# A sequential attention scan, with 128x128 block-diagonal weights stored as 128x32 and multiplied on four 32x32 tiles

## The diff under test

The block-diagonal matrices are stored as 128 partitions x 32 columns, with only the four blocks. Each product with them is issued as four, one per batch, whose weights, moving rows and output rows are all on that batch's 32 partitions (`by_batch`). The score outputs shrink from 128 to 32 columns, so Ein, Eold, D0 and the copies of Apart and Asb do too, and the mask is 128x32. The keys sblk and the coefficients Ct are stored as two halves of 32 rows per batch on 128 partitions, and a product with them is two, added in PSUM. Ct is made by one VectorE transpose of 32x32 blocks, straight from X, and no longer by TensorE and a copy. Some waits of TensorE get a `hold`, a semaphore increment of its own between the wait and the product. The diff, cut to its core:

```diff
-        sblk = [sb(f"sblk{i}", [W, P]) for i in range(2)]
-        Ct = sb("Ct", [W, 2, P])
+        sblk = [sb(f"sblk{i}", [P, CH, S]) for i in range(2)]
+        Ct = sb("Ct", [P, 2, CH, S])
...
-        Eold = [sb(f"Eold{i}", [P, P]) for i in range(2)]
-        shift_mask = [sb(f"shift_mask{i}", [P, P]) for i in range(2)]
-        Ein = [sb(f"Ein{i}", [P, P]) for i in range(2)]
+        Eold = [sb(f"Eold{i}", [P, S]) for i in range(2)]
+        shift_mask = sb("shift_mask", [P, S])
+        mask_old0, mask_in = sb("mask_old0", [P, S]), sb("mask_in", [P, S])
+        Ein = [sb(f"Ein{i}", [P, S]) for i in range(2)]
         Dn = sb("Dn", [P, S])
-        D0 = sb("D0", [P, P])
+        D0 = sb("D0", [P, S])
...
-                for r in range(2):
-                    last = pool.tensor_tensor(shift_mask[r][:].rearrange("p (b i) -> p b i", b=B),
-                                              mask_old[r].rearrange("p (b i) -> p b i", b=B),
-                                              Rz[:, 0:S].unsqueeze(1).to_broadcast([P, B, S]), ALU.add)
-                last.then_inc(masks_ready, 1)
-
-            pool.wait_ge(ld_init, 16 * 5)
-            pool.wait_ge(s0_ready, NG * B + 1)
+                pool.tensor_tensor(shift_mask[:], mask_old0[:], Rz[:, 0:S], ALU.add).then_inc(masks_ready, 1)
...
+            def by_batch(o, l, r, start=True, stop=True):
+
+                for b in range(B):
+                    own = slice(S * b, S * (b + 1))
+                    last = mm(o[own], l[own], r[own], start=start, stop=stop)
+                return last
...
+                    last = by_batch(ps_v[:, half * P:(half + 1) * P], Ct[:, p, h, :], init[:, h, half * P:(half + 1) * P],
+                                    start=(h == 0), stop=(h == CH - 1))
...
-            def every(a):
-
-                return a.unsqueeze(1).to_broadcast([P, B, S])
-
             def weigh(k, weights, rows_, start, stop):
 
-                b_sum = mm(ps_nb[k % 2][:, 0:GX + 1], weights, rows_[:, 0:GX + 1], start=start, stop=stop)
-                a_sum = mm(ps_na[k % 2][:, 0:P].rearrange("p (b i) -> p b i", b=B), weights, every(rows_[:, 0:S]),
-                           start=start, stop=stop)
+                b_sum = by_batch(ps_nb[k % 2][:, 0:GX + 1], weights, rows_[:, 0:GX + 1], start=start, stop=stop)
+                a_sum = by_batch(ps_na[k % 2][:, 0:S], weights, rows_[:, 0:S], start=start, stop=stop)
                 if stop:
                     b_sum.then_inc(b_psum, 1)
                     a_sum.then_inc(a_psum, 1)
 
             def const_part(k, part):
 
-                mm(ps_nb[k % 2][:, 0:GX + 1], ident, part[:, AB:ALEN], stop=False)
-                mm(ps_na[k % 2][:, 0:P], ident, part[:, AG:AG + P], stop=False)
+                by_batch(ps_nb[k % 2][:, 0:GX + 1], const("step"), part[:, AB:ALEN], stop=False)
+                by_batch(ps_na[k % 2][:, 0:S], const("step"), part[:, AG:AG + S], stop=False)
 
             def sweep(t0, k, nb, slot):
 
                 if k >= 2:
                     pe.wait_ge(x_done, t0 + k)
-                    pe.wait_ge(e_done, t0 + k)
+                    hold(pe, "pe", e_done, t0 + k)
                     if k == 2:
                         pe.wait_ge(a_kept, nb)
-                        pe.wait_ge(b_kept, nb)
+                        hold(pe, "pe", b_kept, nb)
                     const_part(k, Asb)
                 else:
                     if k == 1:
+                        pe.wait_ge(x_done, t0 + 1)
+                        hold(pe, "pe", e_done, t0 + 1)
                         const_part(1, Apart)
                     weigh(k, Eold[1][:], R[slot], False, k == 0)
                 if k >= 1:
                     pe.wait_ge(x_done, t0 + k + 1)
-                    pe.wait_ge(e_done, t0 + k + 1)
+                    hold(pe, "pe", e_done, t0 + k + 1)
                     weigh(k, Ein[(k + 1) % 2][:], X[(k + 1) % 2], False, True)
...
-                mm(out_all, Ct[:, slot, :], sblk[q][:], start=False).then_inc(done_all, 1)
-                for b in range(B):
-                    last = mm(out_own[S * b:S * (b + 1), :], Ct[:, slot, S * b:S * (b + 1)],
-                              sblk[q][:, S * b:S * (b + 1)], start=False)
-                last.then_inc(done_own, 1)
+                for out_, done_ in ((out_all, done_all), (out_own, done_own)):
+                    for h in range(CH):
+                        last = by_batch(out_, Ct[:, slot, h, :], sblk[q][:, h, :], start=False, stop=(h == CH - 1))
+                    last.then_inc(done_, 1)
 
             def prep_old0_shift(nb):
-                pe.wait_ge(masks_ready, nb)
-                mm(ps_old, ident, shift_mask[0][:], stop=False)
-                mm(ps_old0n, ident, Rz[:, 0:S], stop=False)
+                hold(pe, "pe", masks_ready, nb)
+                by_batch(ps_old, const("step"), shift_mask[:], stop=False)
+                by_batch(ps_old0n, const("step"), Rz[:, 0:S], stop=False)
 
             def prep_old0(nb, q, slot):
                 key_scores(0, nb, q, slot, ps_old, ps_old0n, old0_all, old0_psum)
 
             def prep_const(nb, slot, part):
 
-                o = ps_a[:, AG:AG + P]
-                oe = o.rearrange("p (b i) -> p b i", b=B)
+                o = ps_a[:, AG:AG + S]
                 if part == 0:
                     pe.wait_ge(zero_ready, nb)
                     pe.wait_ge(e0_ready, nb)
-                    pe.wait_ge(r0_ready, nb)
-                    mm(o, ident, const("mask_in"), stop=False)
-                    mm(oe, D0[:], every(Rz[:, 0:S]), start=False, stop=False)
+                    hold(pe, "pe", r0_ready, nb)
+                    by_batch(o, const("step"), mask_in[:], stop=False)
+                    by_batch(o, D0[:], Rz[:, 0:S], start=False, stop=False)
                 elif part == 1:
-                    mm(oe, Eold[0][:], every(R[slot][:, 0:S]), start=False)
+                    by_batch(o, Eold[0][:], R[slot][:, 0:S], start=False)
                 else:
                     o = ps_a[:, AB:AB + GX + 1]
-                    mm(o, D0[:], Rz[:], stop=False)
-                    mm(o, Eold[0][:], R[slot][:], start=False).then_inc(const_psum, 1)
+                    by_batch(o, D0[:], Rz[:], stop=False)
+                    by_batch(o, Eold[0][:], R[slot][:], start=False).then_inc(const_psum, 1)
...
-                pe.wait_ge(apart_ready, nb)
-                mm(ps_old, ident, shift_mask[1][:], stop=False)
-                mm(ps_old1n, ident, Rz[:, 0:S], stop=False)
+                hold(pe, "pe", apart_ready, nb)
+                by_batch(ps_old, const("step"), Rz[:, 0:S], stop=False)
+                by_batch(ps_old1n, const("step"), Rz[:, 0:S], stop=False)
                 hold(pe, "pe", ct_ready, nb)
                 key_scores(1, nb, p, 1 - p, ps_old, ps_old1n, old1_psum, old1n_psum)
                 const_part(0, Apart)
-                hold(pe, "pe", r1_ready, nb)
-                pe.wait_ge(e1_ready, nb)
+                pe.wait_ge(r1_ready, nb)
+                hold(pe, "pe", e1_ready, nb)
...
-                hold(pe, "pe", x_done, pe.snap(extra) + (n - 1) * FIXED + 1)
-                hold(pe, "pe", e_done, pe.snap(extra) + (n - 1) * FIXED + 1)
-                pe.transpose(ps_ct, X[1][:, S:S + W], ident).then_inc(ct_psum, 1)
...
-                act.activation(D0[:], ident, ACT.Copy, scale=w0).then_inc(zero_ready, 1)
+                act.activation(D0[:], const("step"), ACT.Copy, scale=w0).then_inc(zero_ready, 1)
...
-                act.activation(Ein[k % 2][:], ps_na[k % 2][:, 0:P], ACT.Exp, scale=rz).then_inc(e_done, 1)
+                act.activation(Ein[k % 2][:], ps_na[k % 2][:, 0:S], ACT.Exp, scale=rz).then_inc(e_done, 1)
...
-                        act.copy(Asb[:, AG:AG + P], ps_na0[:, 0:P]).then_inc(a_kept, 1)
+                        act.copy(Asb[:, AG:AG + S], ps_na0[:, 0:S]).then_inc(a_kept, 1)
...
+                v.transpose(Ct[:, p, :, :].rearrange("c h i -> c (h i)"), X[1][:, S:GX]).then_inc(ct_ready, 1)
                 v.tensor_copy(R[p][:, S:GX], X[1][:, S:GX]).then_inc(c_saved, 1)
-                v.wait_ge(ct_psum, nb)
-                v.tensor_copy(Ct[:, p, :], ps_ct).then_inc(ct_ready, 1)
```

More of the change, by code:

```diff
@@ L45 @@
 COL_1 = GX
-AG, AB, AZ = 0, P, P + GX
+CH = W // S
+AG, AB, AZ = 0, S, S + GX
 ALEN = AZ + 1
@@ L61 @@
 _at = 0
-for _name, _n in (("ident", P), ("same", P), ("mask_old0", P), ("mask_old1", P), ("mask_in", P), ("step", S),
+for _name, _n in (("ident", P), ("same", P), ("mask_old0", P), ("mask_in", P), ("step", S),
                   ("one", 1), ("earlier", P), ("batch_before", P), ("any_batch", P),
-                  ("coef01", 2 * W), ("coefT01", 2 * P), ("em8", E), ("keep", NT),
+                  ("coef01", 2 * W), ("em8", E), ("keep", NT),
                   ("row_index", P), ("token_row", NT), ("neg_half", 1), ("eps", 1)):
@@ L100, in build @@
         ps_old0n = ps_misc[:, 96:96 + S]
-        ps_ct = ps_misc[0:W, 128:256]
         ps_flag = ps_z[0:1, 64:65]
```

(93 more changed lines are left out.)

## The program it belongs to

```python
def step(buf, q_i):                       # buf: (B, 64, D), the last 64 values
    ki = concat([buf, zeros((B, 1, D))], axis=1)
    scores = einsum('bwd,d->bw', q_i[:, None, :] * ki, w2_w) + w2_b[0]
    alpha = softmax(scores, axis=1)
    v_i = einsum('bwd,bw->bd', ki, alpha)
    return concat([buf[:, 1:, :], v_i[:, None, :]], axis=1), v_i
q = x @ wq_w + wq_b                       # x: (4, 2048, 256)
_, vs = scan(step, x[:, :64, :], q[:, 64:, :])
v = concat([x[:, :64, :], vs], axis=1)
a = layer_norm(tanh(v) * x + x) * ln_g + ln_b
x = layernorm(x + a)
# mixture of experts: 8 experts, top 2, capacity 2048, 256 -> 1024 -> 256, relu
x = layernorm(x + moe(x))
```

## The kernel as it stood

| what | value |
|---|---|
| time, median of 3 runs | 2208.18 us (2207.95 to 2208.55) |
| span of the profiled execution | 2208.7 us |
| TensorE matmul busy over the span | 1821.9 us, 82% |
| VectorE, ScalarE, GpSimd busy | 1112.9 us, 687.4 us, 709.2 us |
| scan stretch 150 to 700 us: TensorE, VectorE, ScalarE busy | 515.17, 292.91, 179.00 us of 550 |
| granted TensorE clock in that stretch | 0.96 |
| Ein activations (one per sweep) | 508, mean 367 ns |
| one block of the scan (transposes at 600.20 and 615.06 us) | 14.86 us |
| weight loads of 128x128, mean in 500 to 700 us | 188 to 192 ns |

### One profiled run, no edit

The page is one execution under the profiler, slowest core; times in us unless marked ns, Lnnn a source line. Parts: engine busy times, 40 slices in busy tenths (PEclk is TensorE's granted clock), DMA queues, the critical chain, the costliest instruction groups (busy, mean ns, idle before and its releaser), DMA issues.

```text
span 2208.7 us, 45619 instructions
## 1 busy us (share of the span) xinstructions
PE 1821.9 (82%) x14445; PEld 1609.9 (73%) x14445; DVE 1112.9 (50%) x3570; ACT 687.4 (31%) x1681; POOL 709.2 (32%) x1039
## 2 busy tenths in 40 slices
PE   5688899999999999999747899899999999992000
PEld 5577788888888888888635798898889898992000
DVE  2234455555555555555478534443444444334665
ACT  2422233333333333333200344333433344340000
POOL 1122233333333333333301412322132213105786
PEclk9878899999999999999968999999999999996555
DMA  5400000000000000000000121212121221104444
GB/s 125 135 20 9 0 9 9 9 9 9 9 9 9 9 9 9 0 9 9 11 9 10 49 70 56 78 49 87 39 78 48 78 86 41 46 29 155 136 124 128
DMA packets 81158, 100.36 MB, mean 45 GB/s; under 512 B 16561, under 2 KB 70578, under 8 KB 80946
## 3 DMA queue, kind: packets, MB, share of 16 engines
q1 hardware_dynamic: 68786, 65.68, 9.5%
q0 software_dynamic: 12288, 33.57, 5.3%
HBM read 65.67 MB, written 33.56 MB: 45 GB/s over the span
## 4 chain that ended last, share of the span: by engine, by line
PE 59%; issue 18%; POOL 10%; DVE 8%; ACT 3%; DMA 1%; ACTq 0%; POOLq 0%; DVEq 0%; SPq 0%
PE bank L492 58%; POOL wbuf L470 5%; POOL shift_mask L396 2%; DVE h_low L1278 2%; POOL rstd L372 2%; ACT h_high L959 1%; DVE stat L1027 1%; ACT Apart L879 1%; PE bank L783 1%; DVE Asb L1048 1%; ACT arena L843 1%; DVE w_low L1266 1%; DVE mv L1029 1%; POOL vare L370 1%; DVE col L1044 1%
## 5 line engine op out<-in xcount | busy, mean ns | idle before, releaser
L964 ACT ACTIVATE arena<-bank,b1T 128x512 f32<-128x512 f32 x256 | 176.5, 689 | 553.5 <-PE bank L492 553.5
L884 ACT ACTIVATE Ein<-bank,col 128x128 f32<-128x128 f32 x508 | 186.6, 367 | 517.2 <-PE bank L492 471.0
L1278 DVE TENSOR_TENSOR h_low<-arena,h_high 128x512 fp32r<-128x512 f32 x256 | 198.5, 787 | 250.8 <-ACT h_high L959 250.8
L492 PE MATMUL bank<-w_high,h_high 128*128 128x256 f32 x1024 | 296.4, 289 | 23.2 <-DVE h_low L1278 15.3
L445 POOL DMA_INDIRECT stage<-x_rows,slot_token x128 | 137.7, 1076 | 518.7 <-PE bank L783 388.0
L492 PE MATMUL bank<-w_low,h_high 128*128 128x256 f32 x1024 | 291.7, 285 | 0.0
L492 PE MATMUL bank<-w_high,h_low 128*128 128x256 f32 x1024 | 291.4, 285 | 0.0
L492 PE MATMUL bank<-X,Ein 128*128 128x97 f32 x1784 | 277.7, 279 | 1.8 <-ACT Ein L884 1.4
L492 PE MATMUL bank<-Asb,cst 128*128 128x97 f32 (+1 forms) x1536 | 261.2, 293 | 0.0
L492 PEld LDWEIGHTS bank<-X,Ein 128*128 128x128 f32 x1784 | 240.1, 196 | 3.3 <-DVE X L1046 3.1
L492 PEld LDWEIGHTS bank<-Asb,cst 128*128 128x128 f32 x1536 | 203.7, 193 | 28.0 <-issue 13.4
(11 more groups left out here) (172 smaller groups left out, 3107.7 us busy)
## 6 DMA issues: line engine op xcount, KB each, us to landing
wbuf<-in_L_ffn_w SPq DMA_DIRECT2D x16, 1024.0 KB, 8.7
expert_out<-orow SPq DMA_DIRECT2D x32, 512.0 KB, 2.9
stage<-in_L_attn_feature SPq DMA_DIRECT2D x64, 128.0 KB, 2.5
x_rows<-xs SPq DMA_DIRECT2D x16, 512.0 KB
out<-stage SPq DMA_DIRECT2D x64, 128.0 KB, 2.6
xs<-x_rows SPq DMA_DIRECT2D x8, 512.0 KB, 9.0
stage<-x_rows,slot_token POOLq DMA_INDIRECT x128, 2.9
wbuf<-expert_out,slot_get POOLq DMA_INDIRECT x128, 2.9
```

The source lines that it names most:

```text
L492: return pe.matmul(o, l, r, start=start, stop=stop, **kw)
L884: act.activation(Ein[k % 2][:], ps_na[k % 2][:, 0:P], ACT.Exp, scale=rz).then_inc(e_done, 1)
L964: act.activation(h_raw[:, m, :], ps_h[m % len(ps_h)][:], ACT.Relu, bias=b1T[:, bass.ds(e, 1), m:m + 1].rearrange("p o m -> p (o m)")).then ...
L1278: v.tensor_tensor(h_low[:, m, :], h_raw[:, m, :], h_high[:, m, :].bitcast(F32), ALU.subtract).then_inc(h_ready, 1)
```

## Forecast, written ahead of the run

With TensorE no longer the queue, the scan's loop of 1.25 us was to remain; 1.6 us per block from sweeps plus 0.8 at the seam, 2.4 us in 62 blocks minus small losses, 130 us off: 2065 us, range 1970 to 2200.

## On the chip

Change in run time: +15.8%.

The changed kernel took 2559.8 us (2553.89 to 2573.45, four runs) against 2208.06 us for the kernel before; the ratio is 1.158 with an interval of 1.155 to 1.161. The forecast was 2065 us. All of the loss lies in the scan: it ended at about 1080 us and now ends at about 1430, while 700 us of the experts hold 659.40 us of TensorE work before (from 1200 us) and 660.85 us after (from 1560 us). Inside the scan TensorE was idle for 45 of 920 us before (160 to 1080 us) and for 467 of 1264 us now (166 to 1430 us).

What follows compares the result with a forecast made beforehand.

Steps and rivals of the forecast that it cites:

- the sum of TensorE's time: Scan sweep: 32 small records cost 0.4 to 0.6 us of TensorE instead of 0.88, so TensorE stops being the queue.
- The strongest way to slower: Scan: small products dispatched at 0.04 us a record, 1.28 us per sweep instead of 0.88, 508 times; about 2335 us.
- The loop latency: Scan sweep, load through reciprocal and Ein to next load: stays at 1.25 us, hardly less than 1.27.
- side work: VectorE's other work, up to 1.3 us in two of the sweeps; puts the mean sweep at 1.4 instead of 1.63 us.
- The holds: New hold between TensorE's wait and the product in the loop: costs about 0.12 us, from 0.20 of issue behind two holds.
- The clock: A lower granted clock, with TensorE less busy, would give back about half of the gain.
- The seam: Between scan blocks: TensorE's transpose and its copy go, key scores, Apart and Eold shrink; saves about 0.8 us per block.

## Review

### Why the prediction was wrong

**The main cause of the slowdown, 352 us, is that TensorE's loop in the scan no longer stays on the chip.** Four small products in place of most wide ones took the code of a pass of that loop (two blocks of the scan) from 162 to 534 products, by an estimate from four trace records per product some 700 and 2,200 instructions. The changed kernel fetched 353 instruction packets of 16 KB, the one before 51, and TensorE's matmuls stood idle on "issue" (nothing in the trace that they wait for) for 410 us of the changed scan (150 to 1400 us), against 11 us of the scan before (150 to 1079 us). TensorE's idle time in the scan grew by 422 us, while its busy time fell by 77. With only the constant products put back to wide ones (414 products) the packets of the scan vanished and the kernel took 2241.5 us instead of 2559.8. That same kernel with its loop merely written out over four blocks instead of two, no product changed, got the packets back and took 2459.6 us. The 318 us between the first two can be walked in three steps: the changed kernel with four blocks per pass, so half the jumps back, took 2507.5 us in one run (52 less); with the constant products wide as well, 2459.6 (48 less); back at two blocks per pass, 2241.5 (218 less). How much of the loss the code's length makes in the changed kernel itself, with all its products small, no run shows alone: the two runs with small products and shorter loops, 2412.2 and 2260.6 us, still fetched packets and left parts of the computation out.

The Trainium skill, page "Runtime: NRT & Kernel Launch", section "Instruction fetch mechanics", says that TensorE's instruction memory is 128 KiB, 2,048 instructions, refilled in blocks of 16 KiB, and that a taken branch to a target outside the window waits for a fetch. The runs agree on the packet size (5.78 MB in 353 packets) and on the wait at a jump back: the kernel before, with its loop written out to an estimated 3,500 instructions, stood 4.22 us at one. The same section calls crossing a 16 KiB boundary mostly hidden. In the changed kernel it was not: TensorE stopped for 2.50 us between the twelfth and the thirteenth load of one group, and a packet moved in that gap. And the loop probably has to be shorter than 2,048 instructions: by my estimate 1,700 instructions brought no packets, 1,850 brought them, and 1,650 brought them in some passes and not in others, so this estimate alone does not place the limit.

**The step that failed** was the sum of TensorE's time. The prediction took the pace of a burst of sixteen small weight loads as the pace of the whole scan, priced a sweep at 0.4 to 0.6 us of TensorE, and concluded that TensorE stops being the queue. As a burst that is right at the full clock: 16 loads with their matmuls took 0.29 us, 18 ns for each pair, so the 32 of a sweep cost 0.58 us. At half the clock they took 0.44 us, 27 ns each, and the mean clock of this scan was 0.66. The Trainium skill, page "TensorEngine Tiling (Array Packing)", section "Key Properties", says that different tiles load and multiply in parallel; the trace agrees, since a small load lasts 0.13 us in the mean and the next one starts 0.018 us after it. But the stream of instructions behind the burst was put at nothing. Over a whole pass of the loop, 936 matmul records in 44.3 us, it is 47 ns for a load and its matmul, stalls included, and 16.8 us of the pass are stalls.

**The strongest way to slower** was put as small products that are dispatched at 0.04 us a record and not at the pace of the burst, with 2335 us; its own terms give 2361 (0.40 us in 508 sweeps is 203, less 50 at the seams). Its direction was right, its average pace near the 47 ns measured, but by luck, and its price 225 us too low. Its mechanism was not what the trace shows: within a burst the pace was 18 to 27 ns; the time went into seven or eight stalls of 0.6 to 5.9 us per pass, which fall on the work beside the sweeps too.

**The loop latency** was forecast to stay: load, reciprocal, Ein, next load, 1.25 us, with side work 1.4 us in the mean. It did. One sweep of the changed kernel without a stall took 1.35 us, four in a row of the run with wide constant products took 1.36, 1.61, 1.24 and 1.26 us at the full clock, and a whole block there 12.97 us, near the 12.5 us that the forecast works out to. The holds that were priced at 0.12 us each were not tried alone, and the 0.20 us of issue that the price was taken from does not show them: the kernel before has the same 0.20 us ahead of constant products that had no hold (606.11 us), and the changed kernel, with one, 0.17 us (709.03 us). The total was also off by a little in itself: 130 us less than 2208 is 2078, not 2065.

**The clock** was mentioned as something that could give back about half of the gain. In the run with wide constant products it gave back all of it. With the packets gone, the granted clock still went between 0.50 and 1.00, mean 0.76 from 150 to 700 us where it had been 0.96, although TensorE was busy for 498 of those 550 us; blocks of equal work took 12.97 us at 1.00 and 20.56 us at 0.50. This is why that run ended at 2241.5 us, 1.4% above the kernel before, and not at the 2090 us that 62 blocks shorter by 1.9 us would give. Why the clock falls with these products is left open. One useless wide product in six of the eight sweeps raised it only from 0.71 to 0.80 and cost 166 us, in a kernel that still had its stalls. Where a loop was only written out and packets came, the mean clock from 150 to 1079 us fell as well: from 0.98 to 0.95 in the kernel before, from 0.75 to 0.68 in the one with wide constant products. So part of what the code's length costs is paid through the clock.

**The seam** was to gain 0.8 us per block. The transpose on VectorE took 0.24 us. In the changed kernel the gain could not show, as TensorE stood 5.74 us at the seam with the jump back and 2.63 us at the other. In the run with wide constant products, without packets and at the full clock, the way from the last reciprocal of a block to the first of the next took 2.90 us instead of 3.56, so 0.66 us of the 0.8 were there.

### What to carry to other kernels

Before a wide product is cut into small ones inside a loop, count the instructions of one pass of the loop on that engine, not only their durations; a loop that no longer stays on the chip paid here at every jump back looked at (4.0 to 5.9 us) and, where its products were small, in between (0.6 to 2.8 us). In a profile this shows as packets on the instruction queue in a stretch that had none, and as idle time of an engine "on issue" in the middle of a group whose operands are ready. A cheap test is to write the unchanged loop out over more blocks. A loop that was resident then shows what its length would cost (40 and 218 us more here); one that is fetched anew in every pass gets faster, as it jumps back less often (52 us less here, in one run).

### What the runs showed of the hardware

- The same instruction stream of wide products, in a loop of an estimated 3,500 instructions instead of 700, costs 40 us of 2208 (ratio 1.013 to 1.020), and at 1,400 nothing measurable in one run (2204.0 us).
- A loop near the limit is resident in some passes and not in others of the same run: two blocks in 24.6 us without packets and in 39.1 us with nine, 6.7 us of the difference idle and 7.8 us at a lower clock.
- Two wide constant products in a sweep in place of eight small ones made the kernel 318 us faster, though two such wide products take 0.44 us and eight small ones 0.29 at the full clock; with both loops fetched anew the difference was 48 us.
- From 150 to 700 us a scan with TensorE busy 91% of the time had a mean granted clock of 0.76, another with 94% one of 0.96: the busy share of the page does not tell the clock.
